# Closing normalisation inside the grouped-query stage, batch by batch, with GpSimd normalising

## The chip, the cores and the metric

The kernel runs on one NeuronCore of a Trainium2 chip. The metric is the device time of one execution in microseconds (us). Before the change it is 1798.92 us, the median of three runs (1796.83 to 1799.4).

## The reference, cut to what matters

The program is one decoder layer (self-attention, cross-attention, MLP) followed by a grouped-query cross-attention layer with a closing layer norm, in float32, on x of shape (8, 256, 512). The change touches only the end of the second layer:

```python
q = hidden_state @ Wq + bq            # 32 query heads of 16
k = encoder_hidden_state @ Wk + bk    # 8 key and value heads
v = encoder_hidden_state @ Wv + bv
scores = jnp.einsum('bkgld,bksd->bkgls', q, k) * scale + mask
attn = jax.nn.softmax(scores, axis=-1)
out = jnp.einsum('bkgls,bksd->bkgld', attn, v).transpose(0, 3, 1, 2, 4).reshape(b, l, H)
x = out @ Wo + bo + hidden_state
mu = jnp.mean(x, axis=-1, keepdims=True)
var = jnp.var(x, axis=-1, keepdims=True)
return (x - mu) * jax.lax.rsqrt(var + EPS) * gamma + beta
```

## The kernel before, in words

The program has five stages, each a block with its own semaphores, closed by a barrier of all engines: self-attention, cross-attention, MLP, grouped-query attention (names beginning with gqa), and last_norm. All of x stays in SBUF as 16 tiles of 128 tokens by 512 columns, two tiles (TOK = 2) for each of the 8 batches.

The grouped-query stage (attention_stage with small heads) is a software pipeline over the batches. A step works on batch b in 32 slots, one for each unit (a unit is one query head). It projects q, k and v for batch b + 1 in the same slots and finishes batch b - 1 (output projection, output sum, statistics) in slots 14 to 19. The steps for batches 1 to 6 are three passes of a loop of two steps; the steps before and after it are written out. Each engine has its own program and goes through it strictly in order; semaphores tie the engines together.

For a unit u the order is: TensorE computes its scores (L584) one slot ahead; VectorE adds the mask and takes the maximum in slot u (L778); ScalarE takes the exponential (L488); GpSimd multiplies by the inverse sum in slot u + 2 (L436, SUM_LAG = 2); TensorE transposes the probabilities in slot u + 5 (L595, LAG = 5); ScalarE and VectorE evacuate them in turn (L481, L787); TensorE multiplies by the values (L617). GpSimd also adds the output bias to x in slot 8 (L428).

Input tiles pass through one small buffer, xn: in slots 0 and 1 VectorE copies the next batch's tiles of x into it (L704), TensorE turns them in slots 3 and 4, SP then loads the encoder tiles into it (L344), and TensorE turns those in slots 12 and 13. From there on xn is idle until the next step.

The projected heads are laid out for the scores by small DMAs from SBUF to SBUF, issued by SP in stack(): 12 for the first half of the queries (L374, after the scores of unit 15), 24 for the keys (L364, after VectorE has split the key projection in slot 22), and 12 for the second half of the queries (L374, after the scores of unit 31). A step of SP is written out in this order: mask load (L349), two encoder loads, first query stack, key stack, second query stack.

After the last batch's statistics (L765), last_norm aggregates all 16 tiles (L873, L877). ScalarE takes the square root. VectorE then normalises eleven tiles with two scalar_tensor_tensor each (L1167, L1172); the other five go over ScalarE (L1151) and GpSimd (L1180, L1182). SP stores each tile as it comes (L1142).

Of the kernel before, what the change touches and what calls it, by code (L numbers as in the profile page):

```python
# [29 lines left out]
P = 128  # L30
# [110 lines left out]
def attention_stage(nc, ctx, name, shared, out, *, q_src, weights, biases, norm, mask, mask_kind,  # L141
                    enc, heads, kv_heads, first_stage=False):
# [57 lines left out]
    if norm:  # L200
        n_scale, n_bias = sb("n_scale", [P, D]), sb("n_bias", [P, D])

# [3 lines left out]
    def out_bank(t):  # L206
# [11 lines left out]
        stack_zero sp_passed dve_passed""", w_in=w_in, enc_loaded=enc_loaded, stacked=stacked)  # L218
# [35 lines left out]
    N_CONST = 7 if small else 4  # L254
# [59 lines left out]
    def _(sp):  # L314
# [9 lines left out]
        if norm:  # L324
            for dst, src in ((n_scale, norm[0]), (n_bias, norm[1])):
                sp.dma_start(dst[:, :], row_of(src, D)).then_inc(s.norm_in, 16)

# [48 lines left out]
        def step(b, attend, project, finish):  # L376
            if not project:
                return
# [23 lines left out]
            for u in order:  # L402
                stack(u, p)

        over_batches(sp, step)

    @block.gpsimd
    def _(pool):
# [5 lines left out]
        if small:  # L414
# [4 lines left out]
            nc.gpsimd.memset(value[:, :, :, :, :], 0.0).then_inc(s.value_zero, 1)  # L419
        pool.wait_ge(s.const_in, 16 * N_CONST)  # L420
        nc.gpsimd.tensor_scalar(q_bias[:, :], q_bias[:, :], QS, None, ALU.mult).then_inc(s.neg_bias, 1)
# [8 lines left out]

        def step(b, attend, project, finish):
            for t in range(NU if attend else SUM_LAG):
                for u, ub in unit_at(t, SUM_LAG, b, attend, finish):
# [7 lines left out]
        over_batches(pool, step)  # L441

# [227 lines left out]
    def _(dve):  # L670
# [9 lines left out]
        if norm:  # L680
            if first_stage:
                dve.wait_ge(s.x_first, 16 * EARLY)
                first_stats(0, TOK * EARLY)
                dve.wait_ge(s.x_stats, TOK * EARLY)
            aggregate(nc, shared, 1e-5, 0, EARLY_TILES).then_inc(s.stats_in, 1)
            inverse_roots(0, EARLY_TILES, 1)
        if small:
# [63 lines left out]
        def add_out(t, b):  # L751
# [5 lines left out]
            nc.vector.tensor_tensor(tile, out_bank(t).rearrange("p (a d) -> p a d", a=1), tile,  # L757
                                    ALU.add).then_inc(s.out_added, 1)

        def take_stats(t, b):  # L760
            dve.wait_ge(s.out_added, at(b, TOK, t + 1))
            n = at(b, TOK, t)
            tile = x[:, n, :] if isinstance(n, int) else x[:, bass.ds(n, 1), :]
            st = stats[:, n, :] if isinstance(n, int) else stats[:, bass.ds(n, 1), :]
            nc.vector.bn_stats(st, tile).then_inc(s.stats_done, 1)  # L765

# [28 lines left out]
        def step(b, attend, project, finish):  # L795
# [18 lines left out]
            for t in range(NU if attend else TAIL):  # L814
# [22 lines left out]
                if finish and attend:  # L837
                    for i in range(TOK):
                        if t == out_slots[2 * i + 1] + 1:
                            add_out(i, prv(b))  # L840
                        if t == out_slots[2 * i + 1] + 2:
                            take_stats(i, prv(b))
                for j, p in evacuated_at(t, b, project, attend):
# [15 lines left out]
            if not attend:  # L859
# [260 lines left out]
def last_norm(nc, ctx, shared, gamma, beta, out):  # L1120

    x, mean, rstd = shared["x"], shared["mean"], shared["rstd"]
    scale = ctx.enter_context(nc.sbuf_tensor("last_scale", [P, D], F32))
    bias = ctx.enter_context(nc.sbuf_tensor("last_bias", [P, D], F32))
    shift = ctx.enter_context(nc.sbuf_tensor("last_shift", [P, TILES], F32))
    s = semaphores(nc, ctx, "last", """const_in stats_in std_in rstd_in shift_in centred dve_ready
        normed scaled pool_ready stored""")
    ON_POOL = range(2, TILES, 3)
    block = ctx.enter_context(nc.Block())

    @block.sync
    def _(sp):
        sp.dma_start(scale[:, :], row_of(gamma, D)).then_inc(s.const_in, 16)  # L1133
        sp.dma_start(bias[:, :], row_of(beta, D)).then_inc(s.const_in, 16)
        for i in range(TILES):
            b, t = divmod(i, TOK)
            on_pool = len([n for n in ON_POOL if n <= i])
            if i in ON_POOL:
                sp.wait_ge(s.pool_ready, on_pool)
            else:  # L1140
                sp.wait_ge(s.dve_ready, i + 1 - on_pool)
            sp.dma_start(out[b, t * P:(t + 1) * P, :], x[:, i, :]).then_inc(s.stored, 16)  # L1142
        sp.wait_ge(s.stored, 16 * TILES)

    @block.scalar
    def _(act):
        act.wait_ge(s.stats_in, 1)
        nc.scalar.activation(rstd[:, :], rstd[:, :], ACT.Sqrt).then_inc(s.std_in, 1)
        act.wait_ge(s.shift_in, 1)
        for i in ON_POOL:  # L1150
            nc.scalar.activation(x[:, i, :], x[:, i, :], ACT.Identity, bias=shift[:, i:i + 1],  # L1151
                                 scale=rstd[:, i:i + 1]).then_inc(s.normed, 1)

    @block.vector
    def _(dve):
        aggregate(nc, shared, 1e-6).then_inc(s.stats_in, 1)
        dve.wait_ge(s.std_in, 1)
        nc.vector.reciprocal(rstd[:, :], rstd[:, :]).then_inc(s.rstd_in, 1)
        dve.wait_ge(s.rstd_in, 1)
        nc.vector.scalar_tensor_tensor(out=shift[:, :], in0=mean[:, :], scalar=-1.0, in1=rstd[:, :], op0=ALU.mult,  # L1160
                                       op1=ALU.mult).then_inc(s.shift_in, 1)
        dve.wait_ge(s.const_in, 32)
        tiles = [i for i in range(TILES) if i not in ON_POOL]
# [94 lines left out]
```

## Time and profile before

| what | value |
|---|---|
| median of three runs | 1798.92 us |
| the profiled execution's own time | 1803.7 us |
| its span, first to last instruction | 1801.9 us |
| mean granted clock of TensorE | 0.925 of full speed |
| busy: TensorE, VectorE, ScalarE, GpSimd | 1525.0, 1315.5, 1080.0, 664.6 us |

Times inside the program are from one profiled execution. "Us to landing" is the time from a DMA's issue until its data has arrived. A row of the timeline has its start (in us from the span's start), its duration, engine, source line, operation, output and inputs with the shape, and in brackets the engine's idle time before it and what ended it. SPq is SP issuing DMAs.

### The profile page before, as it was taken

The numbers are of one execution on the slowest core, as the hardware profiler recorded it, in microseconds if no ns is written. First come the engines' busy times: TensorE is split into PE (matmuls) and PEld (weight loads), VectorE is DVE, ScalarE is ACT, GpSimd is POOL, SyncE is SP. The second block draws the span as 40 slices with busy tenths as digits, with TensorE's granted clock in tenths as the row PEclk, the third lists the DMA queues.
The fourth block names the chain that finished last, engine by engine and source line by source line (L and its number), as shares of the span: only waits on it lengthen the run. The fifth ranks groups of instructions, "written<-read, shape, count | busy, mean of one in ns | idle before, by whom it ended". The sixth has DMA issues, their size and how long they took to land. (4 is left out here: it accounts for less than half of the span.)

```text
span 1801.9 us, 37454 instructions
## 1 busy us (share of the span) xinstructions
PE 1525.0 (85%) x11072; PEld 1285.6 (71%) x11072; DVE 1315.5 (73%) x4111; ACT 1080.0 (60%) x3221; POOL 664.6 (37%) x600
## 2 busy tenths in 40 slices
PE   4899999975888889885499999998689989989981
PEld 4678777755777777774399999997577768767761
DVE  4889888865878887884756666655468778877886
ACT  3667776763666666663633333333377878877881
POOL 0444444440444443442100000001256656655673
PEclk9899999987999999997699999999699999999996
DMA  7222222215333332321500000000322231222102
GB/s 252 70 69 73 70 75 68 76 27 171 86 82 82 86 88 76 84 71 39 167 1 1 0 0 0 0 0 27 103 66 67 64 80 41 61 64 79 46 19 105
DMA packets 121547, 118.77 MB, mean 66 GB/s; under 512 B 26016, under 2 KB 102176, under 8 KB 121376
## 3 DMA queue, kind: packets, MB, share of 16 engines
q1 hardware_dynamic: 121376, 116.82, 23.5%
q8 instruction: 66, 1.08, 0.3%
q14 instruction: 105, 0.86, 0.2%
HBM read 40.19 MB, written 4.19 MB: 25 GB/s over the span
## 5 line engine op out<-in xcount | busy, mean ns | idle before, releaser
L436 POOL TENSOR_TENSOR gqa_prob<-gqa_prob,gqa_inv 128x512 f32<-128x512 f32 x256 | 264.2, 1045 | 206.5 <-DVE gqa_inv L769 205.9
L488 ACT ACTIVATE gqa_prob<-gqa_prob,gqa_neg_max 128x256 f32<-128x256 f32 x512 | 255.7, 503 | 39.0 <-DVE gqa_neg_max L778 38.2
L436 POOL TENSOR_TENSOR cross_prob<-cross_prob,cross_inv 128x512 f32<-128x512 f32 x128 | 142.4, 1112 | 245.3 <-DVE cross_inv L769 245.3
L778 DVE CUSTOM_DVE_ANT_0 gqa_prob<-bank,gqa_masks 128x256 f32<-128x256 f32 x512 | 194.5, 418 | 38.7 <-PE bank L584 32.2
L436 POOL TENSOR_TENSOR self_prob<-self_prob,self_inv 128x512 f32<-128x512 f32 x128 | 141.7, 1107 | 216.2 <-DVE self_inv L769 216.2
L974 ACT ACTIVATE mlp_ring<-bank,mlp_b_col 128x256 f32<-128x256 f32 x128 | 61.1, 478 | 209.9 <-DVE mlp_hid_lo L1069 120.1
L488 ACT ACTIVATE self_prob<-self_prob,self_neg_max 128x256 f32<-128x256 f32 x256 | 128.8, 506 | 75.5 <-DVE self_neg_max L778 75.4
L595 PE MATMUL bank<-ident,gqa_prob 128*128 128x128 f32 x1024 | 158.8, 279 | 14.4 <-DVE gqa_prob_t L787 8.1
L488 ACT ACTIVATE cross_prob<-cross_prob,cross_neg_max 128x256 f32<-128x256 f32 x256 | 128.5, 505 | 51.4 <-DVE cross_neg_max L778 51.0
L584 PE MATMUL bank<-gqa_k_stack,gqa_q_stack 96*128 96x256 f32 x512 | 129.1, 335 | 30.3 <-DVE gqa_neg_max L778 23.5
L92 PE MATMUL bank<-mlp_xt_hi,mlp_w_hi 128*128 128x256 f32 x512 | 145.9, 285 | 7.9 <-DVE mlp_xt_lo L1103 7.9
L93 PE MATMUL bank<-mlp_xt_lo,mlp_w_hi 128*128 128x256 f32 x512 | 145.8, 285 | 0.0
L94 PE MATMUL bank<-mlp_xt_hi,mlp_w_lo 128*128 128x256 f32 x512 | 145.7, 285 | 0.0
L943 POOL TENSOR_TENSOR x<-x,mlp_b_row 128x512 f32 (+1 forms) x16 | 25.0, 1584 | 315.5 <-DVE mlp_xn L1083 287.7
L595 PEld LDWEIGHTS bank<-ident,gqa_prob 128*128 128x128 f32 x1024 | 119.8, 143 | 25.1 <-issue 13.1
L778 DVE CUSTOM_DVE_ANT_0 self_prob<-self_prob,self_offset 128x256 f32<-128x256 f32 x256 | 115.8, 488 | 24.3 <-DVE self_prob L821 24.3
L778 DVE CUSTOM_DVE_ANT_0 cross_prob<-cross_prob,cross_offset 128x256 f32<-128x256 f32 x256 | 113.0, 476 | 25.4 <-DVE cross_prob L821 25.4
L584 PEld LDWEIGHTS bank<-gqa_k_stack,gqa_q_stack 96*128 96x128 f32 x512 | 79.4, 196 | 68.6 <-DVE gqa_neg_max L778 40.0
L92 PE MATMUL bank<-mlp_w_hi,mlp_hid_hi 128*128 128x512 f32 x256 | 101.9, 398 | 19.1 <-DVE mlp_hid_lo L1069 19.1
L787 DVE COPY gqa_prob_t<-bank 128x512 f32<-128x512 f32 x128 | 87.0, 680 | 41.7 <-PE bank L595 39.1
L481 ACT ACTIVATE cross_prob_t<-bank 128x512 f32<-128x512 f32 x128 | 75.4, 589 | 64.6 <-PE bank L595 60.7
L481 ACT ACTIVATE gqa_prob_t<-bank 128x512 f32<-128x512 f32 x128 | 75.4, 589 | 56.2 <-PE bank L595 55.1
(192 smaller groups left out, 4907.0 us busy)
## 6 DMA issues: line engine op xcount, KB each, us to landing
self_k_stack<-self_part_hi SPq DMA_DIRECT2D x128, 64.0 KB, 2.0
self_q_stack<-self_part_hi SPq DMA_DIRECT2D x128, 64.0 KB, 2.0
cross_q_stack<-cross_part_hi SPq DMA_DIRECT2D x128, 64.0 KB, 2.0
cross_k_stack<-cross_part_hi SPq DMA_DIRECT2D x128, 64.0 KB, 2.0
mlp_ring<-in_L_xattn_w SPq DMA_DIRECT2D x32, 256.0 KB, 3.9
gqa_q_stack<-gqa_part_hi SPq DMA_DIRECT2D x128, 64.0 KB, 2.0
x<-in_x SPq DMA_DIRECT2D x8, 512.0 KB, 7.9
self_k_stack<-self_part_lo SPq DMA_DIRECT2D x64, 64.0 KB, 2.0
```

The source lines that it names most:

```text
L92: nc.tensor.matmul(out, sh, mh, start=first, stop=False)
L93: nc.tensor.matmul(out, sh, ml, start=False, stop=False)
L94: return nc.tensor.matmul(out, sl, mh, start=False, stop=last)
L436: nc.gpsimd.tensor_tensor(pr, pr, inv[:, u % PROBS, :].rearrange("p (t a) -> p t a", a=1) .broadcast_to([P, TOK, TOKENS]), ALU.mult).then_ ...
L481: nc.scalar.activation(prob_t[:, u % (2 * QUAD), :, :].rearrange("p t n -> p (t n)"), pt_bank[u % 2][:, :], ACT.Copy).then_inc(s.pt_odd if ...
L488: ins = nc.scalar.activation(pr, pr, ACT.Exp, bias=neg_max[:, u % PROBS, h:h + 1], scale=-1.0, accum_out=sums[:, u % PROBS, h:h + 1])
L584: ins = nc.tensor.matmul(score_bank[u % 2][:, t * TOKENS:(t + 1) * TOKENS], q_stack[:, q_group, t * P:(t + 1) * P], k_stack[:, b[1] % stac ...
L595: ins = nc.tensor.transpose(pt_bank[u % 2][:, c:c + P], prob[:, u % PROBS, t, kt * P:(kt + 1) * P], ident[:, :])
L778: ins = nc.vector.tensor_tensor_reduce(out=prob[:, t % PROBS, h, :], in0=src, in1=offset[:, buf, h, :], scale=1.0, scalar=BIG, op0=ALU.add ...
L787: nc.vector.tensor_copy(prob_t[:, u % (2 * QUAD), :, :].rearrange("p t n -> p (t n)"), pt_bank[1][:, :]).then_inc(s.pt_odd, 1)
L943: nc.gpsimd.tensor_tensor(tile, tile, b2_row[:, :].rearrange("p (a d) -> p a d", a=1), ALU.add).then_inc(s.x_biased, 1)
L974: nc.scalar.activation(lin[:, n % 2, c], bank[:, c], ACT.Identity, bias=bias)
```

## The change

The stage last_norm goes away. The grouped-query stage gets an argument, final (gamma, beta, epsilon), and its two constants are loaded with the stage's other constants. xn gets a second name, y. The sum of projected output and x now goes to y instead of back to x. VectorE takes statistics, aggregate and variance plus epsilon of a batch in slots 17, 19 and 20. GpSimd raises the variance to the power -0.5 in slot 22 (FINAL_SLOT) and then does one part per slot in slots 23 to 28, each ahead of the slot's own L436: subtract the mean and multiply by the inverse root, for tiles 0 and 1; multiply by gamma, for both; add beta, for both. SP stores the two tiles at the end of its step, behind the second query stack. VectorE waits for those stores before it copies the next batch's first tile into xn, in slot 0. For the last batch VectorE itself normalises, tile by tile, with GpSimd taking the power.

```diff
+    if final:
+        f_scale, f_bias, exponent = sb("f_scale", [P, D]), sb("f_bias", [P, D]), sb("exponent", [P, TOK])
...
+        y = xn
+    FINAL_SLOT = out_slots[3] + 5
     @block.sync
+        if final:
+            small_in += [(f_scale[:, :], row_of(final[0], D)), (f_bias[:, :], row_of(final[1], D))]
+
+        def store(t, b):
+            passed(sp, s.f_normed, at(b, TOK, t + 1), s.sp_passed)
+            n = at(b, TOK, t)
+            rows = out.rearrange("b (t p) d -> (b t) p d", p=P)
...
+                sp.dma_start(rows[bass.ds(n, 1)].rearrange("a p d -> p a d"), y[:, t:t + 1, :]).then_inc(s.stored, 16)
...
             for u in order:
                 stack(u, p)
+            if final and finish:
+                for t in range(TOK):
+                    store(t, prv(b))
     @block.gpsimd
+        def inverse_root(start, end, n):
+            pool.wait_ge(s.f_var_in, n)
+            nc.gpsimd.tensor_tensor(f_rstd[:, start:end], f_var[:, start:end], exponent[:, start:end],
+                                    ALU.pow).then_inc(s.f_rstd_in, 1)
+        def final_part(part, t, b):
+            tile, n = y[:, t, :], at(b, TOK, t + 1)
+            if part == 0:
+                nc.gpsimd.tensor_scalar(tile, tile, f_moments[:, t, 0:1], f_rstd[:, t:t + 1], ALU.subtract,
+                                        ALU.mult).then_inc(s.f_centred, 1)
+            elif part == 1:
+                passed(pool, s.f_centred, n, s.pool_passed)
+                nc.gpsimd.tensor_tensor(tile, tile, f_scale[:, :], ALU.mult).then_inc(s.f_scaled, 1)
+            else:
+                passed(pool, s.f_scaled, n, s.pool_passed)
+                nc.gpsimd.tensor_tensor(tile, tile, f_bias[:, :], ALU.add).then_inc(s.f_normed, 1)
         def step(b, attend, project, finish):
             for t in range(NU if attend else SUM_LAG):
+                if final and attend and finish and t >= FINAL_SLOT:
+                    k = t - FINAL_SLOT
+                    if k == 0:
+                        inverse_root(0, TOK, at(prv(b), 1, 1))
+                        pool.wait_ge(s.f_rstd_in, at(prv(b), 1, 1))
+                    elif k <= 3 * TOK:
+                        final_part((k - 1) // TOK, (k - 1) % TOK, prv(b))
     @block.vector
         def normalise(t, p):
             wait(dve, s.proj_done, at(prv(p), NP, last + 1))
+            if final and t == 0 and not isinstance(p[0], int):
+                dve.wait_ge(s.stored, at(prv(prv(p)), 16 * TOK, 1))
+                dve.sem_inc(s.dve_passed, 1)
...
+            dst = tile
+            if final:
+                dst = y[:, t:t + 1, :]
...
+        def final_moments(start, end, b):
+            for t in range(start, end):
+                dve.wait_ge(s.f_stats_in, at(b, TOK, t + 1))
+                dve.sem_inc(s.dve_passed, 1)
+                nc.vector.bn_aggr(f_moments[:, t, :], f_stats[:, t, :]).then_inc(s.f_moments_in, 1)
+            dve.wait_ge(s.f_moments_in, at(b, TOK, end))
+            nc.vector.tensor_scalar(f_var[:, start:end], f_moments[:, start:end, 1], final[2], None,
+                                    ALU.add).then_inc(s.f_var_in, 1)
+        def last_tile(t, b):
+            nc.vector.scalar_tensor_tensor(out=y[:, t, :], in0=y[:, t, :], scalar=f_moments[:, t, 0:1], in1=f_scale[:, :],
+                                           op0=ALU.subtract, op1=ALU.mult).then_inc(s.f_centred, 1)
+            dve.wait_ge(s.f_rstd_in, BATCHES + t)
+            dve.wait_ge(s.f_centred, at(b, TOK, t + 1))
+            nc.vector.scalar_tensor_tensor(out=y[:, t, :], in0=y[:, t, :], scalar=f_rstd[:, t:t + 1], in1=f_bias[:, :],
+                                           op0=ALU.mult, op1=ALU.add).then_inc(s.f_normed, 1)
+            if not attend and final:
+                for t in range(TOK):
+                    add_out(t, prv(b))
+                    take_stats(t, prv(b))
+                    final_moments(t, t + 1, prv(b))
+                    if t > 0:
+                        last_tile(t - 1, prv(b))
+                last_tile(TOK - 1, prv(b))
-def last_norm(nc, ctx, shared, gamma, beta, out):
...
-            last_norm(nc, stage, shared, L1["gamma"], L1["beta"], out)
```

## Rows read from the trace of the kernel before

**Rows 1.** The page's first part: busy time, share of span and instructions of each engine.
```profile
PE 1525.0 (85%) x11072; PEld 1285.6 (71%) x11072; DVE 1315.5 (73%) x4111; ACT 1080.0 (60%) x3221; POOL 664.6 (37%) x600
```

**Rows 2.** The chain of waits in order of time: start, duration, engine and line.
```profile
1778.78 1.67 DVE x L1167
...
1790.45 0.66 DVE x L1172
```

**Rows 3.** Timeline of the end of the run, VectorE's last instructions.
```profile
1766.80 0.69 DVE L757 TENSOR_TENSOR x<-bank,x 128x512 f32<-128x512 f32 x1 [2.06 <-PE bank L94]
1767.41 1.28 DVE L765 BATCH_NORM_STATS2 stats<-x 128x6 f32<-128x512 f32 x2
...
1796.99 1.40 DVE L1172 SCALAR_TENSOR_TENSOR x<-x,rstd,last_bias 128x512 f32<-128x512 f32 x2
```

**Rows 4.** Groups by line from 1755 us on, VectorE: count, busy us, mean ns.
```profile
L877 DVE TENSOR_SCALAR rstd<-moments 128x16 f32<-128x16 f32 x1 | 0.2, 168 | 0.0
```

**Rows 5.** VectorE's timeline at five turns of a batch, copy of tile 0.
```profile
1413.70 0.90 DVE L704 COPY gqa_xn<-x 128x512 f32 x1
...
1475.43 0.42 DVE L704 COPY gqa_xn<-x 128x512 f32 x1
...
1532.18 0.90 DVE L704 COPY gqa_xn<-x 128x512 f32 x1
...
1594.05 0.42 DVE L704 COPY gqa_xn<-x 128x512 f32 x1
...
1651.17 0.90 DVE L704 COPY gqa_xn<-x 128x512 f32 x1
```

**Rows 6.** SP's timeline at the same turns; the first six follow one turn.
```profile
1398.84 1.23 SPq L364 DMA_DIRECT2D gqa_k_stack<-gqa_part_hi  x2
...
1415.16 0.60 SPq L374 DMA_DIRECT2D gqa_q_stack<-gqa_part_hi  x1
...
1422.21 0.60 SPq L374 DMA_DIRECT2D gqa_q_stack<-gqa_part_hi  x1
1423.11 0.39 SPq L349 DMA_DIRECT2D gqa_masks<-in_mask_Bx1xSxS_ff  x1
1423.83 1.44 SPq L344 DMA_DIRECT2D gqa_xn<-in_ctx  x2
...
1456.18 2.50 SPq L364 DMA_DIRECT2D gqa_k_stack<-gqa_part_hi  x4
...
1481.10 0.60 SPq L374 DMA_DIRECT2D gqa_q_stack<-gqa_part_hi  x1
...
1541.05 0.60 SPq L374 DMA_DIRECT2D gqa_q_stack<-gqa_part_hi  x1
...
1599.65 0.60 SPq L374 DMA_DIRECT2D gqa_q_stack<-gqa_part_hi  x1
...
1659.44 0.60 SPq L374 DMA_DIRECT2D gqa_q_stack<-gqa_part_hi  x1
```

**Rows 7.** DMA issues by tensor: count, KB each, median us to landing.
```profile
gqa_xn<-in_ctx SPq DMA_DIRECT2D x16, 256.0 KB, 3.3
...
out_rows<-x SPq DMA_DIRECT2D x16, 256.0 KB, 2.1
```

**Rows 8.** Groups by line, 1400 to 1768 us, GpSimd: count, busy us, mean ns.
```profile
L436 POOL TENSOR_TENSOR gqa_prob<-gqa_prob,gqa_inv 128x512 f32<-128x512 f32 x203 | 209.6, 1045 | 134.5 <-DVE gqa_inv L769 134.0
L428 POOL TENSOR_TENSOR x<-x,gqa_o_bias 128x512 f32 x10 | 12.7, 1292 | 0.0
```

**Rows 9.** GpSimd's timeline at the stage's start and in the last batch's second half.
```profile
1265.74 0.75 POOL L421 TENSOR_SCALAR gqa_q_bias<-gqa_q_bias 128x4 f32<-128x4 f32 x1
...
1740.92 2.04 POOL L436 TENSOR_TENSOR gqa_prob<-gqa_prob,gqa_inv 128x512 f32<-128x512 f32 x2 [0.31 <-DVE gqa_inv L769]
...
1754.77 2.04 POOL L436 TENSOR_TENSOR gqa_prob<-gqa_prob,gqa_inv 128x512 f32<-128x512 f32 x2 [0.19 <-DVE gqa_inv L769]
```

**Rows 10.** Windows of 2 us: busy us of each engine, granted clock, DMA share, GB/s.
```profile
1474.00:1476.00 2.00, 0.68 (x4) 0.41 (x4) 1.18 (x3) 1.03 (x4) 0.61 (x1) 0.50 0.25 63
```

More of the change, by code:

```diff
@@ L253, in attention_stage @@
     N_DMA = {"q": 3, "k": 6 if small else 3}
-    N_CONST = 7 if small else 4
+    N_CONST = (7 if small else 4) + (2 if final else 0)
+    FINAL_SLOT = out_slots[3] + 5
     def in_slot(t, slot, b, attend, finish):
@@ L403, in step @@
                 stack(u, p)
+            if final and finish:
+                for t in range(TOK):
+                    store(t, prv(b))
         over_batches(sp, step)
+        if final:
+            sp.wait_ge(s.stored, 16 * TILES + 1)
     @block.gpsimd
@@ L441, in _ @@
         over_batches(pool, step)
+        if final:
+            for t in range(TOK):
+                inverse_root(t, t + 1, BATCHES + t)
     @block.scalar
@@ L686, in _ @@
             inverse_roots(0, EARLY_TILES, 1)
+        if final:
+            dve.sem_inc(s.stored, 1)
         if small:
@@ L756, in add_out @@
             tile = x[:, n:n + 1, :] if isinstance(n, int) else x[:, bass.ds(n, 1), :]
-            nc.vector.tensor_tensor(tile, out_bank(t).rearrange("p (a d) -> p a d", a=1), tile,
+            dst = tile
+            if final:
+                dst = y[:, t:t + 1, :]
+                if t == 0:
+                    dve.wait_ge(s.stored, at(b, 16 * TOK, 1))
+                    dve.sem_inc(s.dve_passed, 1)
+            nc.vector.tensor_tensor(dst, out_bank(t).rearrange("p (a d) -> p a d", a=1), tile,
                                     ALU.add).then_inc(s.out_added, 1)
@@ L842, in step @@
                             take_stats(i, prv(b))
+                    if final and t == FINAL_SLOT - 2:
+                        final_moments(0, TOK, prv(b))
                 for j, p in evacuated_at(t, b, project, attend):
@@ L858, in step @@
                         inverse_roots(EARLY_TILES, TILES, 2)
-            if not attend:
+            if not attend and final:
+                for t in range(TOK):
+                    add_out(t, prv(b))
[4 more added lines that the diff above has]
+                last_tile(TOK - 1, prv(b))
+            elif not attend:
                 for t in range(TOK):
@@ L1117, in _ @@
         over(dve, step)
-def last_norm(nc, ctx, shared, gamma, beta, out):
[L1122 to L1163, printed above, removed]
-        for n in range(len(tiles) + 1):
-            if n < len(tiles):
-                i = tiles[n]
-                nc.vector.scalar_tensor_tensor(out=x[:, i, :], in0=x[:, i, :], scalar=mean[:, i:i + 1], in1=scale[:, :],
-                                               op0=ALU.subtract, op1=ALU.mult).then_inc(s.centred, 1)
-            if n >= 1:
-                i = tiles[n - 1]
-                dve.wait_ge(s.centred, n)
-                nc.vector.scalar_tensor_tensor(out=x[:, i, :], in0=x[:, i, :], scalar=rstd[:, i:i + 1], in1=bias[:, :],
-                                               op0=ALU.mult, op1=ALU.add).then_inc(s.dve_ready, 1)
-    @block.gpsimd
-    def _(pool):
-        pool.wait_ge(s.const_in, 32)
-        for n, i in enumerate(ON_POOL):
-            pool.wait_ge(s.normed, n + 1)
-            nc.gpsimd.tensor_tensor(x[:, i, :], x[:, i, :], scale[:, :], ALU.mult).then_inc(s.scaled, 1)
-            pool.wait_ge(s.scaled, n + 1)
-            nc.gpsimd.tensor_tensor(x[:, i, :], x[:, i, :], bias[:, :], ALU.add).then_inc(s.pool_ready, 1)
@@ L1236, in build @@
                             norm=None, mask=a["mask_Bx1xSxS2_ff0"], mask_kind="added",
-                            enc=a["ctx_2048"], heads=32, kv_heads=8)
-        with stage_of(nc) as stage:
-            last_norm(nc, stage, shared, L1["gamma"], L1["beta"], out)
+                            enc=a["ctx_2048"], heads=32, kv_heads=8, final=(L1["gamma"], L1["beta"], 1e-6))
 def kernel(**inputs):
```

19 lines of the change are left out of this document (17 added, 2 removed).

## The prediction

> **What bounds the kernel now.** The page comes first: TensorE is busy 85% and VectorE 73% of the span, GpSimd 37% [rows 1], so on average there seems to be room for more on GpSimd. The average says nothing of the two stretches that the change touches. The chain of waits shows the first: the run ends in a stretch in which only VectorE sets the pace, first 1.67 us an instruction, while GpSimd does its share of the tiles, and then 0.66 [rows 2]. The timeline of the end gives its length: the last batch's second tile has its output added at 1766.80 + 0.69 = 1767.49, and VectorE's last instruction ends at 1796.99 + 1.40 = 1798.39 [rows 3], 30.9 us later, TensorE idle.
>
> The second stretch is the turn from one batch to the next in the grouped-query stage, and there the row to look at is SP's. Within one step SP opens the key stack at 1398.84, goes on to the second query stack at 1415.16 and ends at 1422.21 + 0.60 = 1422.81 [rows 6]: 24 + 12 = 36 transfers in 23.97 us, 0.67 us each, back to back. But VectorE copies the next batch's first tile into xn at 1413.70 [rows 5], 9.1 us before SP is through. Today nobody waits for that.
>
> **The change part by part.**
>
> *The stage removed.* From 1767.49 on, the new end is: one statistics instruction, 1.28 / 2 = 0.64 [rows 3]; an aggregate and an add of epsilon, each priced by the 128x16 add at 0.17 [rows 4], 0.34; four scalar_tensor_tensor at the undisturbed 0.66 [rows 2], 2.65; the last ends at 1771.12 instead of 1798.39. Tile 1's power on GpSimd lies beside tile 0's two instructions. The store, the wait for it and the way out of the stage (1801.9 - 1798.39 = 3.5 us) stay as they were. Gain 27.3 us. If the four ran at the disturbed 1.67, it would be 23.2.
>
> *The store and the wait for it.* In a step, SP now issues the previous batch's two stores after the second query stack, and VectorE in slot 0 of the next step may not overwrite xn (it is y) until they have landed. This wait is in the loop body, so in batches 1 to 6; the one in batch 1 is met from the start, five are real. The stores are issued where the mask load stands today, 1423.11 - 1422.81 = 0.30 after the last stack transfer, and the second 0.7 later (0.39 and a gap of 0.3) [rows 6]. A store of 256 KB from SBUF to out_rows lands in 2.1 us, the encoder load of the same size in 3.3 [rows 7]. I take the store's own row and 0.1 for the wake-up: 0.30 + 0.7 + 2.1 + 0.1 = 3.2 us behind the last stack transfer. Those end at 1422.81, 1481.70, 1541.65, 1600.25 and 1660.04 [rows 6]; VectorE comes to its copy at 1413.70, 1475.43, 1532.18, 1594.05 and 1651.17 [rows 5]. The differences are 9.1, 6.3, 9.5, 6.2 and 8.9, 39.9 in all, and with 5 x 3.2 the waits are 55.9 us. By the load's 3.3 it is 61.9.
>
> Queued behind the waiting VectorE are the maximum of unit 1 and all later ones. ScalarE has only unit 0's exponentials, TensorE has unit 1's scores and the next transposition and then waits for the maximum: nothing else of the batch can go on, so a wait costs its full length. Nor does it come back: from VectorE's copy to SP's next key stack is 1456.18 - 1413.70 = 42.5 us [rows 5, 6], and that stretch starts anew after the wait. So from wait to wait a batch takes 42.5 + 24.0 + 3.2 = 69.7 us (some 71 where the loop turns back), where it took 56.8 and 61.7 [rows 5]. The mask load and the encoder loads, now 1.4 us later on SP, are wanted from slot 7 on, behind the wait: nothing.
>
> *GpSimd in the loop.* Six slots (23 to 28) get one 128x512 instruction each beside the 1.045 us of the probabilities; the tensor_tensor that adds a bias to x takes 1.29 [rows 8], and I price all six by it (bounds 1.045 and the 1.67 of the disturbed end). The power of two columns I price by the 128x4 instruction, 0.75 [rows 9]. No row shows a power: between 0.1 and 5 us an instruction, an estimate of mine, from nearly free to four times the 1.29. Slots 22 to 32 take 1413.70 - 1398.84 = 14.86 us [rows 5, 6], 1.49 a slot. In six slots GpSimd has 6 x 2.335 + 0.75 = 14.8 us of work and 8.9 us of time, so it falls 5.8 behind. A transposition waits for its unit three slots after GpSimd's turn, 3 x 1.49 - 1.045 = 3.4 us of slack; 2.4 us come through. In five batches they lie inside the wait for the stores, since GpSimd is done by 1398.84 + 8.9 + 5.8 = 1413.6, long before SP gets to the store. Without that cover it would be 2.4 each. In batch 6 nothing covers it: +2.4.
>
> In batch 7 the slots are shorter. GpSimd multiplies 13 units from 1740.92 to 1754.77 + 2.04 = 1756.81 [rows 9], and the last transposition follows. With the power and six parts ahead of the last 12 units it ends at 1741.96 + 0.75 + 12 x 1.045 + 6 x 1.29 = 1763.0: +6.0 after rounding down.
>
> The Trainium skill prices one part lower. Its GPSIMD Engine Reference, section 3.1 Elementwise, has 769 ns for 512 elements in a tight loop with one input and says that two inputs cost more; by that, the two parts with only scalars beside the tile would save 1.0 us a batch and the last two terms would be 1.4 and 5.0. No run here shows a GpSimd tensor_scalar of this shape.
>
> *Small things.* Two aggregates and one add of 0.17 [rows 4] in each of 7 batches on VectorE: 0 to 3.5 us, I take 2. The output sum goes to y instead of x, an instruction for an instruction. Two more constants at the stage's start stand behind GpSimd's clearing and ahead of the key weights on SP: 0, at most 0.9.
>
> *Sum.* -27.3 + 55.9 + 2.4 + 6.0 + 2.0 = +39.0. On the profiled execution (1803.7, of it 1.8 outside the span) that is 1842.7; that execution lies 4.8 above the median of the runs, 1798.9, from which I count: **1838 us**, slower.
>
> **The rivals.**
>
> *The wait costs nothing (faster).* If SP reached the stores before VectorE's copy, only -27.3 + 2.0 and GpSimd's exposed part remained (5 x 2.4 + 2.4 + 6.0 = 20.4 at worst, 6.0 at best): 1780 to 1794. It decides at the point where the last stack transfer ends 3.2 us before the copy; the rows have it 6.2 to 9.5 us after it, five times of five. For it speaks only that GpSimd's lag makes VectorE later. 6%.
>
> *Part of the wait is given back.* While VectorE waits, ScalarE and GpSimd empty their queues and TensorE goes on by a slot, so that the slots after the wait run faster: two slots, 3.0 us, each time, 15 us in all: 1823. Against it: the next key stack opens 42.5 us after the copy whatever came before, also where the loop turns back and engines had stood still. 14%.
>
> *The wait costs more than its length.* TensorE's granted clock is 0.50 (1.2 GHz) just after such a standstill today [rows 10]; a longer one in all five batches, stores landing 1.2 us later behind the stack transfers, and a power of 5 us in the two uncovered places: 5 x (2 + 1.2) + 3 x 4.25 = +29 at most, half of it likely: 1852. Against it: the turn has its slow stretch already, so only a longer one would be new. 17%.
>
> *The change does not do what it says*: if the power were so slow that GpSimd became the bound in every batch, all of 1838 would be exceeded; it needs more than the 10 us that the waits cover. 3%, above 1860.
>
> **How the numbers follow.** The forecast has 60%. From the sum alone, with the terms' bounds (closing 23.2 to 27.3, stores 55.9 to 61.9, GpSimd 5 to 14, small 0 to 3.5), it reaches from 1832 to 1855. To take in most of the second and third rival I let the range go from 1818 to 1857; outside are the first rival, the slow power and a little of the others, under two in ten. A measurement here tells 0.2%, 3.6 us, from no change. Faster by more 0.06, within it 0.01, slower 0.93.
>
> **What would show it.** In the changed profile VectorE's copy into gqa_xn has idle time before it that ends with a DMA of out_rows, five times, some 12 us (twice nearer 9.5); SP's two out_rows issues stand right behind the twelfth transfer of the second query stack; copy to copy is 70 us instead of 57 and 62; TensorE's clock dips once per batch, in the wait; GpSimd shows six instructions of about 1.3 us in slots 23 to 28; VectorE's last instruction ends some 4 us after its last addition of an output. Wrong would be: no idle time ahead of the copy, stores ahead of the stack transfers, a copy-to-copy time that stays at 57 and 62, or a GpSimd power of several us.

## The result, and the profile after

The changed kernel takes 1844.24 us (median; 1843.76 to 1848.39), the kernel before beside it 1798.23 us: a ratio of 1.0261, with a 95% interval of 1.0244 to 1.0279. It is 46.0 us slower; 39 were predicted. The profiled execution has a span of 1842.0 us, 40.1 above the span of before.

The page's busy line, to be set beside [rows 1]:

```profile
PE 1555.8 (84%) x11072; PEld 1308.3 (71%) x11072; DVE 1295.9 (70%) x4098; ACT 1072.5 (58%) x3214; POOL 718.4 (39%) x642
```

The page hardly tells what happened: VectorE has 20 us less work than before, GpSimd 54 us more, and no engine is busy for more than 84% of the span. TensorE has the same 11072 matmuls and is busy 31 us longer with them. A lower clock goes with it: in the grouped-query stage the mean granted clock is 0.87, where it was 0.94 (one window over the stage, after then before; the columns are its bounds and length, the busy us of PE, PEld, DVE, ACT and POOL with the number of instructions, the granted clock, the DMA share and GB/s):

```profile
1260.00:1842.00 582.00, 478.19 (x3648) 384.89 (x3648) 382.20 (x1629) 377.93 (x1276) 353.86 (x326) 0.87 0.22 60
```

```profile
1266.00:1768.00 502.00, 443.04 (x3648) 359.76 (x3648) 372.79 (x1599) 378.63 (x1276) 284.27 (x273) 0.94 0.23 60
```

The stage alone has +35 us of busy time for TensorE, in 3648 matmuls as before, and GpSimd has 70 us more there; the 16 us that it did in last_norm are gone, hence the 54 of the page.

The turn of a batch tells more. SP's timeline at the first turn, to be set beside [rows 6] (start, duration, queue, tensors, count):

```profile
1394.05 2.50 SPq L382 DMA_DIRECT2D gqa_k_stack<-gqa_part_hi  x4
...
1417.71 0.60 SPq L392 DMA_DIRECT2D gqa_q_stack<-gqa_part_hi  x1
1418.64 1.07 SPq L344 DMA_DIRECT2D out_rows<-gqa_xn  x2
1419.99 0.41 SPq L367 DMA_DIRECT2D gqa_masks<-in_mask_Bx1xSxS_ff  x1
```

The 36 stack transfers take from 1394.05 to 1418.31, 24.3 us, and the two stores come straight behind them, as the diff has it. VectorE's timeline, its copies of tile 0 into xn, is to be set beside [rows 5]; the bracket is the idle time ahead of the copy and what ended it:

```profile
1351.03 0.90 DVE L767 COPY gqa_xn<-x 128x512 f32 x1
...
1421.64 0.43 DVE L767 COPY gqa_xn<-x 128x512 f32 x1 [6.34 <-issue]
...
1493.69 0.43 DVE L767 COPY gqa_xn<-x 128x512 f32 x1 [2.81 <-DMA out_rows<-gqa_xn]
...
1562.95 0.43 DVE L767 COPY gqa_xn<-x 128x512 f32 x1 [4.95 <-issue]
...
1634.68 0.43 DVE L767 COPY gqa_xn<-x 128x512 f32 x1 [2.63 <-DMA out_rows<-gqa_xn]
...
1703.90 0.43 DVE L767 COPY gqa_xn<-x 128x512 f32 x1 [4.95 <-issue]
```

In the kernel before, the copy ahead of those in [rows 5] is this:

```profile
1357.23 0.90 DVE L704 COPY gqa_xn<-x 128x512 f32 x1
```

Five turns take 1703.90 - 1351.03 = 352.9 us, where before they took 293.9 (1357.23 to 1651.17): +58.9 us, or 70.6, 72.1, 69.3, 71.7 and 69.2 us a batch. Each copy stands 3.3 to 4.3 us behind SP's last stack transfer. But the idle time ahead of the copies is only 21.7 us in all. The other 37 us are in the same turns, and the copies' brackets don't show them: VectorE comes to the copy late. Before, it was there 14.86 us after the key stack opened [rows 5, 6]; now it is there at 1421.64 - 6.34 = 1415.30, 21.25 us after 1394.05. In the five turns it is 6.4 to 8.3 us late in this sense.

GpSimd's timeline says why (the first tile's instruction, then its successors, up to where it has caught up):

```profile
1394.18 2.09 POOL L470 TENSOR_SCALAR gqa_xn<-gqa_xn,gqa_f_moments,gqa_f_rstd 128x512 f32<-128x512 f32 x1
1396.23 1.04 POOL L491 TENSOR_TENSOR gqa_prob<-gqa_prob,gqa_inv 128x512 f32<-128x512 f32 x1
1397.26 2.08 POOL L470 TENSOR_SCALAR gqa_xn<-gqa_xn,gqa_f_moments,gqa_f_rstd 128x512 f32<-128x512 f32 x1
...
1408.25 3.03 POOL L491 TENSOR_TENSOR gqa_prob<-gqa_prob,gqa_inv 128x512 f32<-128x512 f32 x3
```

From 1394.18 to 1411.28 GpSimd has no idle time, and at 1408.25 three units of probabilities stand one behind the other: it is behind by that much. TensorE's waits over the whole stage (engine and line, the one waited for: us, times, longest) put GpSimd second:

```profile
PE bank L642 <- DVE gqa_neg_max L870: 37.9, 30, 6.0
PE bank L653 <- POOL gqa_prob L491: 29.8, 28, 1.6
```

In the kernel before, the wait of the transpositions for GpSimd was 1.2 us. Windows of 2 us at the first turn, as in [rows 10]:

```profile
1408.00:1410.00 2.00, 2.00 (x17) 0.73 (x18) 0.69 (x1) 0.29 (x2) 2.00 (x3) 0.50 0.32 82
1418.00:1420.00 2.00, 0.00 (x0) 0.00 (x0) 0.00 (x0) 0.00 (x0) 0.00 (x0) 1.00 0.51 163
1424.00:1426.00 2.00, 2.00 (x12) 2.00 (x11) 1.27 (x6) 1.68 (x6) 1.71 (x3) 0.50 0.00 0
```

In the middle one all five columns are empty: that is the wait for the stores, and only the DMA engines move. TensorE's clock is at 0.50 (1.2 GHz) twice in the turn: after the standstill, and already before it, while GpSimd is behind.

The end of the run, to be set beside [rows 3]:

```profile
1833.69 0.69 DVE L826 TENSOR_TENSOR gqa_xn<-bank,x 128x512 f32<-128x512 f32 x1 [0.55 <-PE bank L94]
...
1838.02 0.75 DVE L856 SCALAR_TENSOR_TENSOR gqa_xn<-gqa_xn,gqa_f_rstd,gqa_f_bias 128x512 f32<-128x512 f32 x1
```

From the end of the last addition, 1834.38, to the end of VectorE's last instruction, 1838.77, there are 4.4 us, where there were 30.9: the closing stage gives back 26.5 us, as meant.

So the account of the two profiled executions is: closing -26.5; five turns +58.9; the last two batches, from the copy at 1703.90 to the last addition 129.8 us against 115.6 before, +14.2; end of the span -0.3; and -6.2 ahead of the first turn, of which 5.3 lie in the stages ahead of this one, which the change leaves as they are (the profiled execution of before was 5.5 us above its median, that of the change 0.5 below). Together +40.1; without the -6.2 it is +46.3, beside the 46.0 of the medians.

### The profile page after: what moved, and what is told of

It reads as the page before. It is cut to its first block and busy times, and to the rows that moved or that the text cites. A ratio compares the mean times of both kernels' runs of the same rounds, so it can differ in the third digit from the quotient of the medians.

```text
span 1842.0 us, 37574 instructions
## 1 busy us (share of the span) xinstructions
PE 1555.8 (84%) x11072; PEld 1308.3 (71%) x11072; DVE 1295.9 (70%) x4098; ACT 1072.5 (58%) x3214; POOL 718.4 (39%) x642
## 5 line engine op out<-in xcount | busy, mean ns | idle before, releaser
L653 PE MATMUL bank<-ident,gqa_prob 128*128 128x128 f32 x1024 | 174.7, 299 | 36.8 <-POOL gqa_prob L491 29.8
L1076 ACT ACTIVATE mlp_ring<-bank,mlp_b_col 128x256 f32<-128x256 f32 x128 | 60.9, 476 | 208.8 <-DVE mlp_hid_lo L1171 122.6
L642 PE MATMUL bank<-gqa_k_stack,gqa_q_stack 96*128 96x256 f32 x512 | 138.3, 356 | 45.4 <-DVE gqa_neg_max L870 37.9
L653 PEld LDWEIGHTS bank<-ident,gqa_prob 128*128 128x128 f32 x1024 | 129.8, 153 | 52.2 <-POOL gqa_prob L491 26.6
L546 ACT ACTIVATE cross_prob<-cross_prob,cross_neg_max 128x256 f32<-128x256 f32 x256 | 127.9, 503 | 51.5 <-DVE cross_neg_max L870 51.0
L642 PEld LDWEIGHTS bank<-gqa_k_stack,gqa_q_stack 96*128 96x128 f32 x512 | 87.2, 214 | 85.6 <-DVE gqa_neg_max L870 46.5
L870 DVE CUSTOM_DVE_ANT_0 self_prob<-self_prob,self_offset 128x256 f32<-128x256 f32 x256 | 115.6, 487 | 24.3 <-DVE self_prob L913 24.3
L539 ACT ACTIVATE cross_prob_t<-bank 128x512 f32<-128x512 f32 x128 | 75.3, 589 | 69.0 <-PE bank L653 64.4
```

The source lines that it names most:

```text
L539: nc.scalar.activation(prob_t[:, u % (2 * QUAD), :, :].rearrange("p t n -> p (t n)"), pt_bank[u % 2][:, :], ACT.Copy).then_inc(s.pt_odd if ...
L546: ins = nc.scalar.activation(pr, pr, ACT.Exp, bias=neg_max[:, u % PROBS, h:h + 1], scale=-1.0, accum_out=sums[:, u % PROBS, h:h + 1])
L642: ins = nc.tensor.matmul(score_bank[u % 2][:, t * TOKENS:(t + 1) * TOKENS], q_stack[:, q_group, t * P:(t + 1) * P], k_stack[:, b[1] % stac ...
L653: ins = nc.tensor.transpose(pt_bank[u % 2][:, c:c + P], prob[:, u % PROBS, t, kt * P:(kt + 1) * P], ident[:, :])
L870: ins = nc.vector.tensor_tensor_reduce(out=prob[:, t % PROBS, h, :], in0=src, in1=offset[:, buf, h, :], scale=1.0, scalar=BIG, op0=ALU.add ...
L1076: nc.scalar.activation(lin[:, n % 2, c], bank[:, c], ACT.Identity, bias=bias)
```

## The experiments

Two parts of the change lie on the same turn: VectorE's wait for the stores and GpSimd's six instructions. The profile after shows both, and its brackets can't tell what either would cost alone. The expectations name theories by letters. By A, the waits cost what the prediction says and GpSimd costs only what it falls behind beyond its slack, with the measured durations: 2 x (1.045 + 2.08) + 4 x (1.045 + 1.28) + 0.72 = 16.3 us of work in 8.9 us of slots, 3.4 us of slack, so 3.9 us a turn. By B, GpSimd alone makes the turn longer by what VectorE is late in the profile after, 6.4 to 8.3. By C, the wait costs just the idle time that the brackets show.

**The wait taken away.** The output's sum stays in x, so nothing is overwritten and nobody waits for a store. The function y_of gives the tile's place in x. The first of the three parts is done in two instructions here.

```diff
-        y = xn
...
-            tile, n = y[:, t, :], at(b, TOK, t + 1)
+            tile, n = y_of(t, b), at(b, TOK, t + 1)
             if part == 0:
-                nc.gpsimd.tensor_scalar(tile, tile, f_moments[:, t, 0:1], f_rstd[:, t:t + 1], ALU.subtract,
-                                        ALU.mult).then_inc(s.f_centred, 1)
...
+                nc.gpsimd.tensor_tensor(tile, tile, mu.broadcast_to([P, 1, D]), ALU.subtract).then_inc(s.f_sub, 1)
...
+                nc.gpsimd.tensor_tensor(tile, tile, rs.broadcast_to([P, 1, D]), ALU.mult).then_inc(s.f_centred, 1)
...
-            if final and t == 0 and not isinstance(p[0], int):
-                dve.wait_ge(s.stored, at(prv(prv(p)), 16 * TOK, 1))
-                dve.sem_inc(s.dve_passed, 1)
...
-                dst = y[:, t:t + 1, :]
```

> The sum stays in x and is normalised and stored from there, so that nobody waits for a store before xn is overwritten; GpSimd keeps its work (the part that subtracts and multiplies is done as two tensor_tensor of about 1.04 us instead of one tensor_scalar of 2.08). Theory A (the wait costs its whole length, GpSimd's lag is small without it): 1844 - 59 + 5 x 4 = about 1805 us. Theory B (GpSimd's lag fills most of the wait, and only the idle time seen ahead of the five copies, 21.7 us, comes back): about 1822 us, copy to copy near 64 us instead of 70.6.

Measured: 1823.37 us, 1.014 [1.0121, 1.016] of the kernel before at 1797.1. VectorE's copies have no bracket any more, and yet lie far apart:

```profile
1352.43 0.90 DVE L772 COPY gqa_xn<-x 128x512 f32 x1
...
1416.87 0.90 DVE L772 COPY gqa_xn<-x 128x512 f32 x1
...
1485.92 0.42 DVE L772 COPY gqa_xn<-x 128x512 f32 x1
```

The five turns take 64.4, 69.1, 64.2, 68.8 and 64.3 us, 7.4 more than before on the mean: B, not A. TensorE's clock is low in two stretches ahead of the copy at 1416.87, with GpSimd busy nearly throughout:

```profile
1399.00:1401.00 2.00, 2.00 (x16) 1.15 (x20) 1.06 (x4) 1.77 (x8) 1.82 (x3) 0.50 0.36 90
1409.00:1411.00 2.00, 2.00 (x16) 1.07 (x19) 0.69 (x1) 0.93 (x4) 2.00 (x3) 0.50 0.33 85
```

**GpSimd's parts taken away, the wait kept.**

```diff
-            if part == 0:
-                nc.gpsimd.tensor_scalar(tile, tile, f_moments[:, t, 0:1], f_rstd[:, t:t + 1], ALU.subtract,
-                                        ALU.mult).then_inc(s.f_centred, 1)
...
+            if part == 2:
+                nc.gpsimd.tensor_tensor(tile[:, 0:2], tile[:, 0:2], f_bias[:, 0:2], ALU.add).then_inc(s.f_normed, 1)
```

> The wait for the stores stays, GpSimd's six parts are left out but for two additions of two columns per batch, which only signal; so the output of the first seven batches is not normalised. Theories A and B (SP's chain sets the turn, whatever GpSimd does): the five turns stay at 69 to 72 us copy to copy, the idle time ahead of the copy grows to about 12 and 9 us, and only the uncovered batches 6 and 7 give back their 14 us: about 1830 us. Theory C (GpSimd alone sets the turn, the wait is incidental): 1844 - 5 x 7.5 - 14 = about 1793 us.

Measured: 1833.03 us, 1.0188 [1.0163, 1.0213]: A and B, and C falls. Now the brackets show the wait in full:

```profile
1427.75 0.43 DVE L760 COPY gqa_xn<-x 128x512 f32 x1 [13.32 <-issue]
...
1498.39 0.43 DVE L760 COPY gqa_xn<-x 128x512 f32 x1 [9.63 <-DMA out_rows<-gqa_xn]
...
1567.72 0.43 DVE L760 COPY gqa_xn<-x 128x512 f32 x1 [13.33 <-issue]
...
1639.67 0.43 DVE L760 COPY gqa_xn<-x 128x512 f32 x1 [11.30 <-DMA out_rows<-gqa_xn]
...
1708.27 0.43 DVE L760 COPY gqa_xn<-x 128x512 f32 x1 [12.41 <-issue]
```

They sum to 60.0 us, where the prediction has 55.9, and the five turns are 56.5 us longer than before. The reader should note the words after the arrow: in three of five turns the trace puts the wait down to "issue", though it is the same wait at the same instruction.

**Neither.** Both edits together.

> Sum, store and normalising in x as in the first of these runs, and GpSimd's parts left out but for two additions of two columns per batch; the output of the first seven batches is not normalised. All theories: only the gain of the closing stage is left, 1798 - 26.5 and about 1 to 3 us of small instructions: 1772 to 1776 us. If it is above 1785, something else in the change costs.

Measured: 1781.52 us, 0.99 [0.9875, 0.9926], 15.6 us faster than before, but 5.5 to 9.5 us short of what was expected. The five turns are 4.7 us longer than before. VectorE's waits (from 1000 us to the last addition of an output; us, times, longest) show a part of it:

```profile
DVE gqa_masks L779 <- DMA gqa_masks<-in_mask_Bx1xSxS_ff: 12.8, 6, 5.3
```

In the kernel before the same wait is 5.8 us in 2 times. The mask load stands behind the stores on SP, and without a wait ahead of it VectorE gets to the mask first.

These three and the changed kernel make a table of two by two: neither 1781.5; the parts alone 1823.4 (+41.9); the wait alone 1833.0 (+51.5); both 1844.2 (+62.7). The two costs overlap by 41.9 + 51.5 - 62.7 = 30.7 us. Either of them alone makes the kernel slower than before.

**The stores moved ahead of the second query stack**, all else as in the change:

```diff
+                 if final and finish and u == order[-1]:
+                     for t in range(TOK):
+                         store(t, prv(b))
                  stack(u, p)
-            if final and finish:
-                for t in range(TOK):
-                    store(t, prv(b))
```

> The changed kernel with one move: SP issues the two stores ahead of the second query stack instead of behind it, 8 us earlier. They then land some 19 us after the key stack opens, and VectorE comes to its copy 21 us or more after it, so the wait should cost nothing. Theory A: about 1805 us. Theory B: about 1822 us, as with the sum in x. If SP is held up by the wait for GpSimd's last part, the second query stack is late and it stays near 1840 us.

Measured: 1823.7 us, 1.0143 [1.0115, 1.0172], as without the wait; there is no idle time ahead of the copies. So the wait's price is its place in SP's queue behind the twelve transfers, and not the stores themselves. That the whole wait goes owes something to GpSimd: the stores land 18.2 to 19.2 us after the key stack opens, and VectorE, late by GpSimd's lag, comes 21.1 to 27.0 us after it. Without the lag it would come after some 14.9 us in three of the five turns, as in the kernel before, and part of the wait would stay; no run has the stores there and no lag. What is left here is GpSimd's, and it is B's size again.

The next experiments ask why GpSimd costs 7.4 us a turn and not 3.9. The expectations call S what follows from the slack alone (parts that fit into GpSimd's slots cost nothing), T that each part stretches the turn by its share, whatever the slack, so that four parts of six leave most of the loss, and M that the mask's late load is what the kernel without wait and parts lost.

**ScalarE takes the first part**, and GpSimd's other four are spread over every second slot. VectorE works out the shift for ScalarE (f_shift) in one more small instruction. The sum stays in x, as in the first experiment.

```diff
-                    elif k <= 3 * TOK:
-                        final_part((k - 1) // TOK, (k - 1) % TOK, prv(b))
+                    elif k in (3, 5, 7, 9):
+                        i = (3, 5, 7, 9).index(k)
+                        final_part(1 + i // TOK, i % TOK, prv(b))
...
+                    nc.scalar.activation(tile, tile, ACT.Identity, bias=f_shift[:, k:k + 1],
+                                         scale=f_rstd[:, k:k + 1]).then_inc(s.f_centred, 1)
```

> In x without the wait, as the first run; ScalarE takes the part that subtracts and multiplies (one activation of about 0.80 us per tile), GpSimd keeps gamma and beta, four parts of 1.28 us in every second slot from 25 to 31. Theory S (GpSimd's lag is a matter of how densely its parts stand): 2 x 1.045 + 1.28 = 3.37 us of work in two slots of 2.98 us, 1.6 us in all behind, less than the slack: the lag is gone, the time is that of the run with neither wait nor parts, 1781.5, and some 1 to 4 us: 1783 to 1786. Theory T (any such work of GpSimd in these slots costs in proportion, 42 us for 9.3 us a batch): 5.1 us a batch leave 23 us: about 1804.

Measured: 1782.81 us, 0.9905 [0.9882, 0.9928] of 1800.14: S. The parts divided in this way, and without the wait, the change is faster than the kernel before by 17 us. ScalarE's instruction takes 0.80 us, and TensorE's wait for GpSimd is down from 29.8 us to 6.9. The five turns are 0.7 us longer than with neither wait nor parts.

**The same, with the masks wanted later**: in this stage they are first used in slot 12 instead of 7.

```diff
-    MASK_SLOT = 7
+    MASK_SLOT = 12 if final else 7
```

> The same, and VectorE scales the next batch's mask in slot 12 instead of slot 7 (grouped-query stage only). Theory M (the mask load now stands behind the two stores on SP, and VectorE waits for it in slot 7): 7 us less than the run beside it, about 1777. Without M the same time.

Measured: 1777.09 us, 0.988 [0.985, 0.991]: the version that beats both kernels, 23 us faster than before and 67 faster than the change. No wait for a mask is left. That the time is the 1777 of theory M is in part luck. The two profiled executions are 9.1 us apart; 3.6 of it are in the five turns and 8.2 in the first batch, which M does not have, and in the last two batches 3.8 are lost again. From the last addition of batch 6's output to that of batch 7's it takes 38.9 us here, with the masks in slot 7 34.0. A window there shows TensorE busy throughout at the low clock, with the other engines nearly empty:

```profile
1749.00:1752.00 3.00, 3.00 (x23) 1.74 (x23) 0.69 (x1) 0.01 (x1) 0.87 (x1) 0.50 0.00 0
```

**Neither wait nor parts, and the masks later.** The third experiment's kernel with the edit just shown.

> The run with neither wait nor parts (the first seven batches are not normalised), and the mask scaled in slot 12. Theory M: the 7 us of VectorE's waits for the mask go, 1781.5 becomes 1774.5, which is the closing stage's gain alone with 3 us of small instructions. Without M: 1781.5.

Measured: 1768.28 us, 0.9823 [0.9799, 0.9847], 13.2 us less than without the edit. No wait for a mask is left here either. But M is right only in part: between the two profiled executions, 11.9 us apart, the five turns account for 3.0 us and not for 7. Another 7.1 are in the first batch, from the copy at 1295.49 to the next one at 1349.25, 53.8 us against 60.9 with the masks in slot 7. M did not expect those; the first batch's own wait for the mask, 5.3 us in the third experiment and 5.5 in the kernel before, is not in its 7.

**Four parts in four slots that follow on each other**, the first part left out, no wait.

> In x without the wait; the two parts that subtract and multiply are left out (so the output of the first seven batches lacks them), gamma and beta stay in slots 25 to 28, one per slot. By the prediction's arithmetic GpSimd falls 4 x (2.335 - 1.49) + 0.75 = 4.1 us behind and 3.4 are slack: 0.7 a turn, about 1787 us in all. Theory T (in proportion): 1781.5 + 42 x 5.1 / 9.3 = about 1804.

Measured: 1788.12 us, 0.9946 [0.9929, 0.9963]. T falls, and the time is near the 1787 of the slack's arithmetic: GpSimd has 4 x 2.33 + 0.75 = 10.1 us of work in 6.0 us of slots and 3.4 us of slack, 0.7 too much. The lag itself is twice that. VectorE's copy is 1.4 to 1.5 us late in four of the five turns (16.3 and 20.7 us after the key stack opens, before 14.86 and 19.25) and 3.0 in the last. TensorE does wait for GpSimd here too (waits of the stage):

```profile
PE bank L655 <- POOL gqa_prob L493: 14.5, 19, 1.3
```

What a turn loses can be read at two transpositions, those of the probabilities of units 25 and 26. Unit 25's is the last in this stretch that waits for GpSimd. In the kernel before, at the first turn, GpSimd multiplies units 25 and 26 in the first of these rows and is done with 25 after 1.04 us, at 1406.05; TensorE begins to transpose it at 1407.16, which is 8.3 us after the key stack opened at 1398.84 [rows 6]:

```profile
1405.01 2.04 POOL L436 TENSOR_TENSOR gqa_prob<-gqa_prob,gqa_inv 128x512 f32<-128x512 f32 x2 [0.48 <-DVE gqa_inv L769]
...
1407.16 0.63 PE L595 MATMUL bank<-ident,gqa_prob 128*128 128x128 f32 x4
```

So the slack at this unit is 1.1 us, in all five turns, and not the 3.4 of the arithmetic. In the changed kernel the same transposition begins 13.1 us after the key stack opened at 1394.05, straight behind GpSimd:

```profile
1407.11 0.86 PE L653 MATMUL bank<-ident,gqa_prob 128*128 128x128 f32 x4 [1.26 <-POOL gqa_prob L491]
```

The lag that reaches TensorE is thus 4.7 us in every turn of the change (5.0 in the first experiment) and 1.4 here. What a turn loses beyond that lies behind this transposition. From there to unit 26's TensorE has the same instructions in every kernel. The windows are the first turn of the kernel before, the first two turns of the change, and the first and the last turn of this run:

```profile
1407.17:1410.36 3.19, 3.19 (x36) 2.44 (x35) 2.80 (x16) 2.60 (x9) 2.04 (x2) 1.00 0.31 76
...
1407.11:1411.88 4.77, 4.77 (x34) 3.17 (x35) 1.55 (x6) 1.18 (x6) 4.33 (x5) 0.64 0.23 58
1476.62:1482.58 5.96, 5.96 (x34) 4.36 (x35) 2.00 (x11) 1.55 (x7) 5.21 (x5) 0.50 0.29 73
...
1405.68:1408.89 3.21, 3.21 (x34) 2.46 (x35) 1.54 (x6) 1.15 (x6) 3.21 (x4) 1.00 0.29 73
1650.04:1654.80 4.76, 4.76 (x34) 3.16 (x35) 1.54 (x6) 1.17 (x6) 4.17 (x4) 0.64 0.32 83
```

TensorE is busy throughout, 3.2 us at a granted clock of 1.00, 4.8 at 0.64 and 6.0 at 0.50. In the change that is 1.6 us more than before in the first turn and 2.8 in the other four; with the lag of 4.7 it makes 6.3 and 7.5 of the 6.4 to 8.3 us by which VectorE is late. The two turns of this run show the clock's price by itself: TensorE waits 1.6 us for GpSimd in both, and the copy is 1.5 us late in one and 3.0 in the other. What decides whether the clock falls there is not shown, as those two turns have the same waits.

So the loss isn't proportional to the work given to GpSimd. Within the slack it is next to nothing (0.1 us a turn in the fifth experiment, beside the kernel with neither wait nor parts), a little beyond it 1.1 a turn here, and with all six parts, without the wait, 6.4.

**The masks later in the kernel before**, to see whether the first batch's 7 to 8 us belong to that edit alone.

> The kernel before with one number changed: the grouped-query stage scales the next batch's mask in slot 12 instead of slot 7. Theory M: there SP has no store ahead of the mask load, so of VectorE's waits for the mask only the one of the first batch, 5.5 us, and 0.3 of a later one are there to be saved: about 1792 to 1794 us, and what the version with ScalarE gains beyond that, some 15 us, is the closing stage's. If the move alone gave 13 us as it did with the stores in the queue, it would be 1785 us, and most of that version's gain would be the mask's.

Measured: 1797.45 us, 0.9982 [0.9965, 0.9999] of 1798.36, with single runs from 1789.7 to 1799.5. Its profiled execution, one of the short ones at 1790.24, does have a first batch of 53.0 us instead of 61.1, but most of its runs are no shorter than before. Why the first batch comes out short in some executions and long in others stays open, and so does what part of the sixth and the seventh experiment's gain belongs to it.

Another buffer for y, 4096 bytes a partition, which would take the wait away without touching x, was not tried.

## Why the prediction was right, and where its terms were off

The forecast of 1838 us, slower, has the mechanism: SP reaches the stores only behind the second query stack, VectorE waits for them, and nothing comes back. The 46.0 us measured against 39.0 are terms that were mis-sized, one of them by much.

- **The closing stage**, -27.3 predicted, -26.5 measured. The four last instructions take 3.1 us together, not 2.65, and what stands between the last addition and them 1.3, not 1.0.
- **The five waits**, +55.9 predicted. Alone they are 60.0 us of idle time in the second experiment, and the five turns of the changed kernel are 58.9 us longer, waits, GpSimd's lag and small things together. The working holds up where it was built, on SP's queue: the copy follows the last stack transfer by 3.3 to 4.3 us (3.2 predicted), the next key stack follows the copy by 41.4 to 42.0 (42.5), the stacks take 24.3 to 26.0 (24.0). The stretch after the wait does start anew. With the wait alone the five turns are 56.5 us longer, next to the 55.9, so that 3.5 of the 60.0 come back: neither the rival that gives part of it back (15 us) nor the one in which it costs more than its length (half of 29 us) shows.
- **What the wait looks like** was wrong. About 12 us of idle time ahead of each copy, twice 9.5, were forecast; 6.34, 2.81, 4.95, 2.63 and 4.95 are there. The second experiment has the forecast picture. In the changed kernel VectorE comes 6.4 to 8.3 us late to the same wait and spends that much of it elsewhere.
- **GpSimd's lag** is the step that failed. All six parts were priced by the tensor_tensor at 1.29 us. The groups of GpSimd in the stage (count, busy us, mean ns, idle before) have two of the six higher:

```profile
L470 POOL TENSOR_SCALAR gqa_xn<-gqa_xn,gqa_f_moments,gqa_f_rstd 128x512 f32<-128x512 f32 x14 | 29.1, 2080 | 0.0
L474 POOL TENSOR_TENSOR gqa_xn<-gqa_xn,gqa_f_scale 128x512 f32<-128x512 f32 x14 | 17.9, 1279 | 0.0
L477 POOL TENSOR_TENSOR gqa_xn<-gqa_xn,gqa_f_bias 128x512 f32<-128x512 f32 x14 | 17.8, 1273 | 0.0
...
L463 POOL TENSOR_TENSOR gqa_f_rstd<-gqa_f_var,gqa_exponent 128x2 f32<-128x2 f32 x7 | 5.0, 717 | 0.0
```

  The tensor_tensor is right to 0.02 us, the power right to 0.03; the tensor_scalar is 2.08 us, above the 1.045 to 1.67 that the prediction allowed. That makes the lag 3.9 us by the same working instead of 2.4. A second term of that working is off too, and the trace of before has it: the slack, 3.4 us in the prediction, is 1.1 at unit 25, and 4.7 us reach TensorE (eighth experiment). A third is not in the working: TensorE goes on at a lower clock, 0.64 or 0.50, and is 1.6 to 2.8 us longer over the stretch behind. The Trainium skill's GPSIMD Engine Reference, section 3.1 Elementwise, has 769 ns for 512 elements in a tight loop, as a best case, and says that two inputs cost more. The trace has it the other way round for these two forms: one input and two operations 2.08 us, two inputs and one operation 1.28. The measurement decides.
- **The last two batches**, +2.4 and +6.0 predicted, +5.6 and +8.6 measured, 14.2 against 8.4: from the last copy to the first addition of batch 6's output 86.3 us against 80.7 before, and from there to the last addition 43.5 against 35.0. Of the 14.2, 1.3 stand in the third experiment too, which has neither wait nor parts. Here nothing covers the lag, as the prediction says, and so here its wrong size shows in the time. This is most of the 7 us by which the forecast is low.
- **The cover itself.** The prediction has the lag in the five turns inside the wait, at no cost, and 2.4 us each without it. The first half is right: with the wait alone the five turns are 56.5 us longer than before, with the parts added 58.9. The second half is far off: without the wait it is 7.4 each, 37 us.
- **The rival that the wait costs nothing**, 1780 to 1794, was priced with that 2.4. The chip's answer to it is 1823.4 (first experiment) and 1823.7 (fourth). Had the stores been ahead of the copy, the change would still have been slower than before; of the rival only its point of decision was right.
- **The masks**, "nothing". True while VectorE comes late to its copy: the change has one wait for a mask of 6.9 us, in the first batch, where before there was one of 5.5. In the third experiment the waits are 7.0 us longer than before, and with the masks wanted later the five turns are 3.0 us shorter (seventh).
- **The clock** was said to dip once per batch, in the wait. It dips twice, the first time in the stretch where GpSimd is behind.

## What to carry to other kernels

When a step is moved into a loop whose DMA queue is already in series with the loop's turn, look at where in that queue its transfers land: the store was priced by 24 us of transfers ahead of it, not by its own 2 us, and moving it ahead of twelve of them took the whole wait away, with VectorE coming late as it did. Before work is given to an engine "with room", work out its slots in the stretch where it lands, and read its slack off the trace at the consumer that has least of it, here 1.1 us where the mean slot gave 3.4. Within or near the slack the work cost little (1783 and 1788 us); well beyond it TensorE stood still, its clock fell, and the turn lost 7.4 us where the arithmetic gave 3.9. Two costs that lie on the same turn hide each other, so take them away one at a time and both together; an idle time ahead of a waiting instruction is only what the other cost has left of it.

## What the runs showed of the hardware

- GpSimd's tensor_scalar with two operations on 128x512 takes 2.08 us; the same as two tensor_tensor with a broadcast operand takes 1.04 us each, so having both operations in one instruction saved nothing. ScalarE does the same scale and shift in 0.80 us.
- GpSimd's power of a 128x2 tile takes 0.72 us and of a 128x1 tile 0.78: a tensor_scalar of 128x4 takes 0.62 here and 0.75 before [rows 9].
- TensorE's clock fell to 0.50 (1.2 GHz) not only after the standstill but also ahead of it, in the stretch where TensorE waited for GpSimd time and again (28 waits, 29.8 us in the stage). With 19 such waits, 14.5 us, the stretch behind the last of them is at 1.00 in four turns and at 0.64 in the fifth. The same TensorE instructions take 3.2 us at 1.00 and 6.0 at 0.50. In the drain of the last batch of the fastest version with all its parts it was at 0.50 too, with TensorE busy throughout the window.
- The kernel before with only the masks' slot moved ran from 1789.7 to 1799.5 us; what sets the first batch's 53 or 61 us was not found.
